# Another static order for the five instruction queues of a fused two-layer attention and MLP kernel

## The chip, the cores and the metric

One core of a Trainium2 chip runs the whole kernel. The metric is the device time of one execution in microseconds (us), as the median of the runs shown. Engines: PE (TensorE, matmuls), PEld (its weight loads), DVE (VectorE), ACT (ScalarE), POOL (GpSimd) and SP (SyncE, which here only issues DMAs; its rows are marked SPq).

## The reference

The input x is 16 sequences of 128 rows by 256 columns (float32). Four blocks are added to it one after the other, each behind a layer norm and a tanh gate:

```python
x = x + tanh(g_xattn[0]) * L0_xattn(layernorm(x), ctx, ctx, mask, Wq, bq, Wk, bk, Wv, bv)  # 16 heads of 8, 256 queries, 256 keys
x = x + tanh(g_ffn[0])   * L0_ffn(layernorm(x))   # the 64 rows with the highest router score per sequence: gelu MLP 256 -> 1024 -> 256
x = x + tanh(g_xattn[1]) * L1_xattn(layernorm(x), ctx, ctx)   # 8 heads of 16, no projections
x = x + tanh(g_ffn[1])   * L1_ffn(layernorm(x))   # silu gate, 256 -> 688 -> 256, weights = lut[index]
```

Both attentions have a softmax over 256 keys. The weights of the last block come as indices into a table of 16 values, so the kernel first builds them ("lut" steps).

## The kernel before, in words

The 16 sequences are worked in 8 pairs, p = 0 to 7. A pair goes through layer 0 attention, MLP 0, layer 1 attention and MLP 1. Each piece of that work is a named step: `exp0.4.15` is step 15 of `exp0` for pair 4 (a missing last number is 0, `0-3` is a run of four). Each engine has its own list of steps, the text `ORDER` (line 113), and `program` (line 100) expands it. An engine runs its list strictly in that order. Between engines there are semaphores: each step waits for the results and the free buffers that it needs. So the lists fix who stands behind whom; the waits fix when each may start.

The steps that the text speaks of, for layer i (0 or 1) and pair p:

- `loadx`, `loadc0`, `loadc1` (SP): loads of x, of the context and mask rows for layer 0, of the context for layer 1.
- `query0`, `key0`, `value0` (PE): projections of layer 0. `splitq`, `splitk` (POOL) cut queries and keys into a high and a low part; `storeq`, `storek` (SP) write them to DRAM and `loadq`, `loadk` (SP) read them back in the layout of the score matmuls (QT and KT, 1 MB each, two buffers).
- `max0`, `max1` (PE and DVE): 8 or 16 tiles of scores, whose row maxima DVE takes (line 1034). `turnmax`, `shift` (PE, ACT, DVE, SP): the maxima are turned and written by DMA into rows of QT, so that the next matmul subtracts them.
- `exp0`, `exp1` (PE and ACT): scores minus maxima, then the exponential (line 886). `exp0.p.k` also computes `max0.(p+1).k`: one PE step gives a tile to ACT and one to DVE, and the next such step waits until both have been read. `pv` (PE) multiplies by the values; `out` (ACT copies, SP stores).
- `gather`, `invert`, `spread`, `resid` (SP and DVE): outputs and softmax denominators are read back, inverted, sent through DRAM to all rows, and the attention is added to x.
- `stats`, `scale`, `router`, `rank`, `onehot`, `pick` (DVE, POOL, PE): layer norm and the choice of rows for MLP 0. `up2`, `bias2`, `square2`, `inner2`, `tanh2`, `gelu2`, `down2`, `half2`, `spread` (the one on PE), `add2`: MLP 0.
- `turn3`, `up3`, `tanh3`, `hidden3`, `down3`, `add3`: MLP 1.

Some waits bind the pairs together. `loadc0.(p+2)` waits for `invert0.p` (mask buffer). `loadk0.(p+2)` and `loadq0.(p+2)` wait for the last `exp0.p` (buffer of QT and KT). `exp0.(p+1).0` waits for `loadk0.(p+2)`, `loadq0.(p+2)` and `shift0.(p+1)`. `gather1` waits for `resid0` of the pair in the stage before (one buffer Oc). `resid1.p.1` waits for `add3.(p-1)` (one buffer x3).

The stretch from `exp0.p.0` to the end of `exp0.p.15` is called score phase p below; the stretch from there to `exp0.(p+1).0` is crossing p. In the order before, score phases run, in us from the start: 73.3 to 104.0, 138.9 to 175.5, 219.5 to 260.1, 302.7 to 343.2, 386.0 to 429.8, 472.5 to 514.6, 555.7 to 595.8 and 615.6 to 650.5. Behind the last one stand layer 1 of pairs 5 to 7 and MLP 0 of pair 7 (the tail).

## Time and profile before

| | |
|---|---|
| median of 3 runs | 818.8 us (814.08, 818.8, 819.33) |
| the profiled execution | 822.82 us, span 821.0 us |
| granted TensorE clock, mean | 0.881 of full speed |
| busy share of the span | PE 79%, PEld 47%, DVE 60%, ACT 37%, POOL 16% |
| chain that ended last, by engine | PE 47%, DMA 16%, DVE 13%, issue 10%, SPq 5%, ACT 5%, POOL 4% |
| DMA | 100.48 MB, mean 122 GB/s |

The chain is followed back from the last instruction, at each step to what released it. "issue" is time in which an engine waited for nothing that the profile shows. The busy shares are averages over all stages, so a change in one stage is to be read from the rows of that stage.

### The profile page before, as it was taken

What the parts mean: (1) busy time and instruction counts of PE and PEld (TensorE: products, weight loads), DVE (VectorE), ACT (ScalarE), POOL (GpSimd) and SP (SyncE); (2) the same over time, 40 slices, a digit from 0 to 9 for tenths busy, and PEclk for the clock granted to TensorE, in tenths of its full rate; (3) what the DMA queues carried; (4) which work ended last, traced back from release to release, by engine and by line L of the source; (5) the groups of instructions that cost most, each with busy time, mean ns of one, the idle gap of its engine ahead of it and who ended that gap; (6) DMA issues with size and microseconds to landing.
All of it is one profiled execution on the core that took longest, in us unless ns stands there. A gap on an engine that the chain in (4) does not pass through costs nothing.

```text
span 821.0 us, 12469 instructions
## 1 busy us (share of the span) xinstructions
...
## 2 busy tenths in 40 slices
...
GB/s 193 276 241 88 102 122 189 75 152 84 212 53 166 84 177 129 120 130 181 125 39 211 162 155 27 203 146 141 46 173 140 76 144 93 47 72 42 53 13 14
DMA packets 63018, 100.48 MB, mean 122 GB/s; under 512 B 10464, under 2 KB 20704, under 8 KB 62960
## 3 DMA queue, kind: packets, MB, share of 16 engines
...
## 4 chain that ended last, share of the span: by engine, by line
PE 47%; DMA 16%; DVE 13%; issue 10%; SPq 5%; ACT 5%; POOL 4%; POOLq 0%; DVEq 0%; ACTq 0%
PE pg L616 18%; PE pv L616 8%; PE pf L616 7%; PE mxp L616 7%; DMA Dc<-recips 5%; DVE mx L1034 5%; ACT P L886 3%; PE exq L616 3%; DMA k_rows<-khl 2%; DMA recips<-Dn 2%; DMA mden<-in_mrow 2%; SPq L545 2%; SPq L570 2%; DMA outputs<-OG 2%; DMA QT<-orows 1%
## 5 line engine op out<-in xcount | busy, mean ns | idle before, releaser
L1034 DVE TENSOR_REDUCE mx<-mxp 128x4 f32<-128x1024 f32 x192 | 234.8, 1223 | 116.5 <-PE mxp L616 113.7
L886 ACT ACTIVATE P<-exq 128x1024 f32<-128x1024 f32 x192 | 196.6, 1024 | 178.0 <-PE exq L616 175.0
L616 PE MATMUL mxp<-KT,QT 26*128 26x256 f32 (+1 forms) x768 | 106.0, 357 | 50.6 <-DVE mx L1034 32.5
L616 PEld LDWEIGHTS mxp<-KT,QT 26*128 26x128 f32 (+1 forms) x768 | 64.5, 206 | 121.8 <-DVE mx L1034 66.1
L616 PE MATMUL pv<-P,V 128*16 128x256 f32 (+1 forms) x1536 | 111.6, 413 | 11.3 <-ACT P L886 10.9
L616 PE MATMUL exq<-QT,KT 28*128 28x256 f32 (+1 forms) x768 | 104.3, 351 | 10.1 <-ACT P L886 8.3
L616 PEld LDWEIGHTS exq<-QT,KT 28*128 28x128 f32 (+1 forms) x768 | 63.7, 203 | 34.2 <-issue 19.9
L1149 DVE SCALAR_TENSOR_TENSOR arena<-arena,pg 128x256 f32<-128x256 f32 (+1 forms) x48 | 20.0, 417 | 87.1 <-ACT arena L920 87.1
L616 PE MATMUL pg<-V,arena 128*128 128x512 bf16 (+1 forms) x279 | 66.9, 370 | 3.0 <-DVE V L984 1.8
L616 PE MATMUL pg<-arena,wg 128*128 128x256 f32 (+1 forms) x192 | 58.3, 430 | 12.7 <-DVE arena L1153 11.7
L1182 POOL TENSOR_TENSOR rstd<-rstd,mhalf 128x2 f32<-128x2 f32 x32 | 23.0, 722 | 254.7 <-DVE rstd L940 254.7
L616 PEld LDWEIGHTS pv<-P,V 128*16 128x16 f32 (+1 forms) x1536 | 38.5, 104 | 53.4 <-ACT P L886 18.6
L616 PE MATMUL pg<-wd,arena 128*128 128x256 f32 x192 | 55.1, 405 | 4.6 <-DVE arena L1153 4.6
L616 PE MATMUL pg<-arena,wu 128*128 128x256 f32 (+1 forms) x192 | 53.9, 405 | 0.0
L616 PEld LDWEIGHTS pg<-arena,wg 128*128 128x128 f32 (+1 forms) x192 | 32.8, 191 | 30.9 <-DVE arena L1153 19.8
L616 PE MATMUL pf<-xsT,w 128*128 128x128 f32 x256 | 43.3, 325 | 0.3 <-DVE zz L1119 0.2
L616 PE MATMUL pf<-w,zz 128*128 128x256 f32 x128 | 37.6, 425 | 4.8 <-DVE zz L1125 4.6
L616 PEld LDWEIGHTS pf<-xsT,w 128*128 128x128 f32 x256 | 38.4, 229 | 5.7 <-issue 1.7
L616 PEld LDWEIGHTS pg<-V,arena 128*128 128x128 bf16 x288 | 25.8, 99 | 32.0 <-issue 4.8
L616 PEld LDWEIGHTS pg<-wd,arena 128*128 128x128 f32 x192 | 32.0, 190 | 17.3 <-DVE arena L1153 6.6
L1189 POOL TENSOR_TENSOR khl<-khl,mrA 128x512 f32<-128x512 f32 x8 | 10.6, 1330 | 181.7 <-ACT khl L862 181.7
L616 PEld LDWEIGHTS pg<-arena,wu 128*128 128x128 f32 (+1 forms) x192 | 34.4, 188 | 10.3 <-issue 1.7
...
## 6 DMA issues: line engine op xcount, KB each, us to landing
...
```

Of the source, the lines that this page charges most:

```text
L545: sp.dma_start(k_rows[i][p % 2][:, L.DH * j:L.DH * j + L.DH, :], f32(khl[i][:, part, :])).then_inc(k_stored[i], 16)
L570: sp.dma_start(f32(QT[i][p % 2][L.KMAX + j::L.ROWS, :, :]), f32(src[0:L.H, :])).then_inc(shift_in_place[i], 16)
L616: return nc.tensor.matmul(o, l, r, start=start, stop=stop, skip_group_check=True)
L886: nc.scalar.activation(P[:, u % PR:u % PR + w, :].rearrange("p u t -> p (u t)"), exq[:, 512 * (u % 2):512 * (u % 2) + 512 * w], ACT.Exp, s ...
L1034: nc.vector.tensor_reduce(mx[i][:, b, :, c:c + 5:4].rearrange("p s u -> p u s"), mxp[:, :].rearrange("p (u s t) -> p u s t", u=2, s=2), AX ...
L1149: nc.vector.scalar_tensor_tensor(out=ga1[0:m, :], in0=th[0:m, c % 2, :], scalar=1.0, in1=pg[0:m, 0:T], op0=ALU.add, op1=ALU.mult).then_inc ...
L1182: nc.gpsimd.tensor_tensor(rstd[i][:, :], rstd[i][:, :], mhalf[:, :], ALU.pow).then_inc(norm_steps[i], 1)
L1189: nc.gpsimd.tensor_tensor(kf, kf, mrA[:, :], ALU.mult).then_inc(k_split[0], 1)
```

## The change

All five lists are replaced. The steps of each engine are the same ones (SP 212, PE 944, ACT 395, DVE 770, POOL 81), each with the same instructions, buffers and waits; only their sequence in each list differs. The new lists come from a search whose step durations have TensorE at full clock throughout. The SP list in full, and of PE and DVE the lines that are spoken of:

```diff
     "sp": """
-        loadc1.0 loadc0.0 loadx.0 loadx.1 loadx.2 storeq0.0 storek0.0 loadq0.0 loadc0.1 loadk0.0 storeq0.1 weights.0 weights.1 weights.2 storek0.1
-        loadq0.1 loadk0.1 shift0.0 weights.3 storeq0.2 out0.0.0-2 loadq0.2 out0.0.3 gather0.0 loadc0.2 invert0.0 spread0.0 loadx.3 storek0.2 shift0.1
-        loadk0.2 storek1.0 storeq0.3 loadk1.0 out0.1.0-1 storeq1.0 out0.1.2 loadq1.0 loadq0.3 out0.1.3 gather0.1 loadc0.3 invert0.1 spread0.1 loadx.4
-        storek0.3 shift0.2 loadc1.1 loadk0.3 shift1.0 storek1.1 storeq0.4 loadk1.1 out0.2.0-1 storeq1.1 out0.2.2 loadq1.1 loadq0.4 out0.2.3 gather0.2
-        out1.0 loadc0.4 invert0.2 spread0.2 out1.0.1 storek0.4 shift0.3 loadx.5 loadc1.2 gather1.0 loadk0.4 shift1.1 storek1.2 invert1.0 loadk1.2
-        spread1.0 storeq0.5 out0.3.0-2 storeq1.2 loadq1.2 loadq0.5 out0.3.3 gather0.3 out1.1 loadc0.5 invert0.3 spread0.3 out1.1.1 loadx.6 storek0.5
-        shift0.4 gather1.1 loadc1.3 add3.0 loadk0.5 shift1.2 invert1.1 storek1.3 spread1.1 storeq0.6 loadk1.3 out0.4.0-2 storeq1.3 loadq0.6 out0.4.3
-        loadq1.3 gather0.4 out1.2 loadc0.6 invert0.4 out1.2.1 spread0.4 storek0.6 shift0.5 loadc1.4 loadx.7 gather1.2 loadk0.6 add3.1 storek1.4
-        shift1.3 invert1.2 loadk1.4 spread1.2 storeq0.7 out0.5.0-2 storeq1.4 loadq0.7 out0.5.3 loadq1.4 gather0.5 out1.3 loadc0.7 invert0.5 spread0.5
-        out1.3.1 storek0.7 shift0.6 loadc1.5 gather1.3 loadk0.7 add3.2 invert1.3 storek1.5 shift1.4 spread1.3 loadk1.5 out0.6.0-2 storeq1.5 loadq1.5
...
+        loadx.0 loadx.1 storeq0.0 loadx.2 storek0.0 loadc0.0 loadc0.1 loadk0.0 loadq0.0 storeq0.1 weights.0 weights.1 weights.2 loadq0.1 storek0.1
+        loadk0.1 shift0.0 storeq0.2 loadc1.0 out0.0.0-1 weights.3 out0.0.2-3 gather0.0 invert0.0 loadc0.2 spread0.0 loadq0.2 loadx.3 storek0.2
+        loadk0.2 shift0.1 storek1.0 loadk1.0 storeq0.3 out0.1.0-1 storeq1.0 loadq1.0 out0.1.2-3 gather0.1 loadq0.3 loadc0.3 invert0.1 spread0.1
+        loadx.4 storek0.3 shift0.2 loadc1.1 loadk0.3 storek1.1 loadk1.1 shift1.0 out0.2.0-1 storeq0.4 storeq1.1 out0.2.2 loadq1.1 out0.2.3 gather0.2
+        loadq0.4 invert0.2 loadc0.4 spread0.2 out1.0.0-1 loadx.5 gather1.0 storek0.4 invert1.0 loadc1.2 shift0.3 spread1.0 loadk0.4 storek1.2
+        storeq0.5 loadk1.2 shift1.1 out0.3 storeq1.2 out0.3.1 loadq1.2 out0.3.2-3 loadq0.5 gather0.3 invert0.3 loadc0.5 spread0.3 storek0.5 loadx.6
+        out1.1 loadk0.5 shift0.4 out1.1.1 gather1.1 loadc1.3 invert1.1 spread1.1 storeq0.6 storek1.3 shift1.2 loadk1.3 out0.4 add3.0 out0.4.1
+        storeq1.3 out0.4.2 loadq1.3 out0.4.3 gather0.4 loadc0.6 invert0.4 spread0.4 loadq0.6 out1.2 storek0.6 loadx.7 out1.2.1 shift0.5 loadk0.6
+        loadc1.4 gather1.2 invert1.2 storek1.4 spread1.2 loadk1.4 out0.5 add3.1 out0.5.1 shift1.3 storeq0.7 out0.5.2-3 storeq1.4 gather0.5 loadq1.4
+        invert0.5 loadc0.7 spread0.5 out1.3 loadq0.7 storek0.7 out1.3.1 shift0.6 gather1.3 loadk0.7 invert1.3 spread1.3 loadc1.5 storek1.5 add3.2
...
     "pe": """
...
-        max1.2.6 down3.0.4-5 turnmax0.4 down3.0.6-8 max1.2.7 down3.0.9 values1.2 down3.0.10-11 turnmax1.2 query0.6 rank.3 query0.6.1 exp0.4 pick.3
-        exp0.4.1 up2.3.0-1 pv0.4 exp0.4.2 up2.3.2-3 exp0.4.3 up2.3.4-6 pv0.4.1 exp0.4.4 up2.3.7 exp0.4.5 down2.3.0-2 exp0.4.6 down2.3.3 pv0.4.2
...
-        max1.3.6-7 turnmax1.3 rank.4 query0.7 exp0.5 query0.7.1 exp0.5.1 pick.4 pv0.5 exp0.5.2 up2.4.0-2 exp0.5.3 up2.4.3 pv0.5.1 exp0.5.4 up2.4.4-7
...
-        down3.3.0-1 exp1.4.6 pv1.4.2 max1.5.3 down3.3.2 exp1.4.7 down3.3.3 max1.5.4 down3.3.4 exp0.7 pv1.4.3 max1.5.5 down3.3.5 exp0.7.1 down3.3.6-7
...
-        down3.4.11 down2.7.0-3 max1.6.4-5 down2.7.4-7 max1.6.6 spread.7.0-1 max1.6.7 turnmax1.6 turn3.5 values1.7 up3.5 exp1.6 up3.5.1 exp1.6.1
...
+        down3.0.11 max1.2.7 turnmax0.4 pv1.1.2-3 pick.3 values1.2 up2.3.0-3 turnmax1.2 exp0.4 up2.3.4-7 exp0.4.1 query0.6.0-1 exp0.4.2 down2.3.0-1
...
+        up3.1.8-9 exp1.2.7 max1.3.6 turnmax0.5 pv1.2.2-3 values1.3 max1.3.7 up3.1.10-11 turnmax1.3 rank.4 down3.1.0-1 exp0.5 down3.1.2 exp0.5.1 pick.4
...
+        up3.3.8-9 exp1.4.6 pv1.4.2 max1.5 up3.3.10 exp1.4.7 max1.5.1 up3.3.11 exp0.7 pv1.4.3 max1.5.2 exp0.7.1 down3.3.0-2 max1.5.3 exp0.7.2 pv0.7
...
+        down2.7.2 max1.6.5 down3.4.4-5 max1.6.6 down2.7.3-5 max1.6.7 down2.7.6-7 down3.4.6 turnmax1.6 down3.4.7-11 spread.7.0-1 exp1.6.0-1 values1.7
...
+        turnmax1.7 turn3.6 exp1.7 up3.6.0-1 exp1.7.1-2 up3.6.2-3 exp1.7.3 pv1.7 exp1.7.4 up3.6.4-5 exp1.7.5 pv1.7.1 exp1.7.6 up3.6.6-7 exp1.7.7
+        pv1.7.2-3 up3.6.8-11 down3.6.0-11 turn3.7 up3.7.0-11 down3.7.0-11""",
...
     "dve": """
...
-        stats1.4.1 add3.1 stats1.4.2 max1.3.7 scale1.4 stats0.7 router.4 stats0.7.1 router.4.1 stats0.7.2 router.4.2 shift1.3 scale0.7 onehot.4
...
-        stats3.5 half2.7 max1.6.6 stats3.5.1 add2.7 max1.6.7 stats2.7 stats3.5.2 stats2.7.1-2 scale3.5 scale2.7 shift1.6 hidden3.5.0-5 max1.7.0-1
...
+        max0.3.10 scale2.1 max0.3.11-15 max1.1.0-1 invert0.2 max1.1.2-5 resid0.2.0-1 max1.1.6 stats1.2.0-1 value0b.4 stats1.2.2 invert1.0 stats0.5
+        shift0.3 scale1.2 stats0.5.1 router.2 max1.1.7 stats0.5.2 router.2.1-2 scale0.5 onehot.2.0-1 shift1.1 onehot.2.2-5 resid1.0.0-1 stats3.0
...
+        max1.3.7 scale1.4 router.4 hidden3.1.10 router.4.1-2 stats0.7 hidden3.1.11 onehot.4.0-3 max0.6 onehot.4.4 stats0.7.1 onehot.4.5 max0.6.1-2
...
+        max1.6.5 gelu2.7.1 max1.6.6-7 half2.7 shift1.6 resid1.5 add3.4 resid1.5.1 stats3.5.0-2 add2.7 scale3.5 stats2.7.0-2 scale2.7 hidden3.5.0-7
...
```

## Rows read from the trace of the kernel before

**Rows 1.** Windows of five score phases: bounds, length, busy us (instructions) per engine, clock, DMA

```profile
138.90:175.50 36.60, 35.62 (x340) 19.81 (x345) 27.20 (x42) 19.60 (x23) 6.66 (x7) 0.97 0.30 98
219.50:260.10 40.60, 30.96 (x293) 17.97 (x292) 23.59 (x29) 19.74 (x24) 6.50 (x8) 0.75 0.32 98
386.00:429.80 43.80, 38.58 (x329) 24.74 (x329) 29.09 (x41) 21.28 (x28) 7.02 (x8) 0.83 0.27 85
472.50:514.60 42.10, 36.19 (x324) 22.00 (x324) 28.83 (x44) 21.66 (x28) 8.95 (x10) 0.84 0.24 87
555.70:595.80 40.10, 36.59 (x337) 23.84 (x337) 29.93 (x51) 21.49 (x29) 7.11 (x8) 0.89 0.24 85
```

**Rows 2.** Windows of five crossings, the same columns (PE, PEld, DVE, ACT, POOL, clock, DMA)

```profile
175.50:219.50 44.00, 20.76 (x97) 12.64 (x93) 24.41 (x48) 5.33 (x8) 9.06 (x10) 0.58 0.49 153
260.10:302.70 42.60, 24.84 (x181) 14.53 (x181) 23.53 (x49) 13.95 (x18) 6.72 (x7) 0.66 0.50 163
...
429.80:472.50 42.70, 31.19 (x224) 17.73 (x220) 25.29 (x55) 14.55 (x20) 6.76 (x7) 0.88 0.62 186
514.60:555.70 41.10, 31.13 (x230) 18.57 (x226) 23.94 (x44) 14.89 (x20) 6.10 (x6) 0.90 0.62 188
595.80:615.60 19.80, 17.24 (x155) 10.04 (x151) 10.65 (x15) 11.43 (x14) 1.90 (x2) 1.00 0.58 172
```

**Rows 3.** Timeline of the DMA queue in crossing 4: start, us, queue, line, operation

```profile
433.26 0.33 SPq L577 DMA_DIRECT2D outputs<-OG  x1
436.06 0.37 SPq L558 DMA_DIRECT2D QT<-q_rows  x1
439.43 0.59 SPq L587 DMA_DIRECT2D Dn<-outputs  x1
...
456.53 1.86 SPq L545 DMA_DIRECT2D k_rows<-khl  x3
...
458.94 2.94 SPq L570 DMA_DIRECT2D QT<-orows  x2
...
464.76 0.39 SPq L565 DMA_DIRECT2D KT<-k_rows  x1
```

**Rows 4.** DMA landings of tile KT: from issue to landing, over all 16 loads

```profile
DMA to landing us min/median/max: 5.5/6.7/8.5
```

**Rows 5.** Timeline of the DMA queue in crossing 1, around the gather of pair 1

```profile
176.90 0.93 SPq L558 DMA_DIRECT2D QT<-q_rows  x2
178.59 0.33 SPq L577 DMA_DIRECT2D outputs<-OG  x1
186.74 0.59 SPq L587 DMA_DIRECT2D Dn<-outputs  x1
```

**Rows 6.** Timeline of the DMA queue in crossing 2, around the gather of pair 2

```profile
257.75 2.81 SPq L558 DMA_DIRECT2D QT<-q_rows  x2
264.62 0.33 SPq L577 DMA_DIRECT2D outputs<-OG  x1
268.58 0.59 SPq L587 DMA_DIRECT2D Dn<-outputs  x1
```

**Rows 7.** Timeline of DVE: waits in score phase 4 and crossing 4, in square brackets

```profile
394.60 0.69 DVE L1048 TENSOR_TENSOR Oc<-Oc,Dc 128x512 f32<-128x512 f32 x1 [3.64 <-DMA Dc<-recips]
...
466.44 0.75 DVE L933 BATCH_NORM_STATS2 stat<-xin 128x6 f32<-128x256 f32 x2 [2.84 <-DMA xin<-in_x]
```

**Rows 8.** Timeline of PE and DVE in the tail, around MLP 0 of pair 7

```profile
678.07 1.00 PE L616 MATMUL pf<-oh,xnm 128*128 128x64 f32 x8
...
700.39 1.73 PE L616 MATMUL pf<-y,ohT 64*128 64x256 f32 x4
...
702.16 0.75 DVE L1139 SCALAR_TENSOR_TENSOR x<-pf,tg,x 128x512 f32<-128x512 f32 x1
```

**Rows 9.** Timeline of DVE near the end: the last residual of layer 1

```profile
779.00 0.69 DVE L1048 TENSOR_TENSOR Oc<-Oc,Dc 128x512 f32<-128x512 f32 x1 [1.66 <-DMA Dc<-recips]
783.46 0.75 DVE L1156 SCALAR_TENSOR_TENSOR xnf<-pg,tgx,x 128x512 f32<-128x512 f32 x1 [3.78 <-PE pg L616]
```

214 lines of the change are left out of this document (103 added, 111 removed).

## The prediction

> **What bounds the kernel now.** I first cut the span into score phases and crossings, because the only freedom of the change is what stands where in the lists, and the pairs are tied together by waits. The windows show two kinds of stretch. In a score phase [rows 1] PE is busy 31 to 39 us of 37 to 44, and DVE 24 to 30; each `exp0` step hands one tile to DVE and one to ACT and can't repeat before both are read, so what the lists put between two such steps, on PE or on DVE, lengthens the phase. In a crossing [rows 2] PE is busy only 21 to 31 us of 41 to 44, and the clock falls to 0.58. So a crossing is not set by PE's work. The DMA queue's timeline shows by what [rows 3]: the store of the last outputs goes out at 433.26, the gather that waits for it at 439.43, the split keys of pair 6 are stored at 456.53, the maxima at 458.94, the keys are read back from 464.76. A KT load lands 6.7 us after its issue in the median [rows 4], which is 471.5, and the window of crossing 4 ends at 472.5 [rows 2], when `exp0.5.0` starts. Gather, inversion, `loadc0`, projection, split, store and load thus form a chain of some 42 us that hangs on the wait of `loadc0.(p+2)` for `invert0.p`. Phase plus crossing is the period of one pair, 83 to 87 us; the change can only shorten the phases by moving work out of them, or the links of the chain by what SP and DVE are made to do first.
>
> **The change part by part.** Negative is faster. The steps are the same, so what PE, DVE, ACT and POOL do in total costs nothing; only position counts.
>
> *Score phases.* In phase 4 the new list has run `pick.3` and `up2.3.0-3` before `exp0.4.0`, in the crossing's idle PE, and leaves four `up3.1` steps and one `pv0.4` to after it; two halves of `query0.6` come in. By the instructions of these steps (9, 16, 16, 16 out, 4 in) that is 53 matmuls fewer at 38.58/329 = 0.117 us [rows 1], or 6.2 us of PE. DVE also stood 3.64 us for the spread reciprocals of layer 1 in this phase [rows 7]; in the new list `invert1.1` and `resid1.1` are further apart from its start, behind six maxima. The bounds are 0 and the whole distance to phase 1, the quickest that holds an MLP 0: 43.8 - 36.6 = 7.2. I take -6, nearest to the matmul count. In phase 5 ten `down3.1` steps come in and `turn3.2`, four `up3.2` and one `pv0.5` go: 14 matmuls fewer at 0.112 us, -1.6, but DVE gets `add3.1`, `scale0.7`, `shift1.3` and `invert1.2` and loses four `hidden3`: 0, bounds -2 and +3. In phase 6, 18 matmuls go at 36.59/337 = 0.109 us, 2.0 us: -1, bounds -2 and +2. Phases 0 to 3: 0. Sum -7.
>
> *Crossing 1.* The output store takes 186.74 - 178.59 = 8.15 us until the gather goes, with two 1 MB QT loads issued 1.7 us ahead of it [rows 5]. In crossing 2 the two loads are 6.9 us ahead and the same link takes 3.96 us [rows 6]. The new list puts `loadq0.3` behind `gather0.1`; the other load stays. Between 0 and -4.2; as the moved megabyte now stands ahead of `loadc0.3`, I take -3.
>
> *Crossing 2.* SP now has `gather1.0`, `invert1.0` and `spread1.0` ahead of `loadk0.4`, and `gather1.0` even ahead of `storek0.4`; DVE has `invert1.0` ahead of `shift0.3` and `router.2`. The wait for pair 0's outputs and reciprocals is thus queued in front of the keys. `invert0.2` comes two maxima earlier in return. Bounds -3 and +8 (two DMA round trips like the 3.96 us link); taken +1, since the KT load also waited for its own stored rows before.
>
> *Crossings 0 and 3.* `loadk0` moves ahead of `shift0`: the shift's 2.94 us of issue [rows 3] now follow a load that waits for its rows. Bounds 0 and +6 each; against this `gather0.0` and `gather0.3` lose a QT load in front. Taken +1 and 0.
>
> *Crossing 4.* The link of the store is 439.43 - 433.26 = 6.17 us [rows 3]; `loadq0.6` moves behind `spread0.4`, so I put it nearer to the 3.96 us: -2. `loadk0.6` goes 8.23 us after `storek0.6` [rows 3]; `loadc1.4` and `gather1.2` move behind it, 464.76 - 461.88 = 2.9 us at most with `loadx.7`: -1. DVE stood 2.84 us for `xin` ahead of `router.4` [rows 7]; `stats0.7` now follows the router, -1 of it, as KT would have held the phase anyway. Sum -4, bounds -8 and 0.
>
> *Crossing 5.* `loadq0.7` and `loadq1.4` both move behind `gather0.5`, -3 by the same link; but `storeq1.4` now stands ahead of that gather and waits on POOL's `splitq1.4`, which hangs on MLP 0 of pair 4, now ending one step before the phase does: +1. Sum -2, bounds -4 and +5.
>
> *Crossing 6.* Here no keys are needed, and PE is busy 17.2 of 19.8 us [rows 2]. Of five `max1.5` tiles three move into phase 7, where PE's work otherwise stays the same. -2, bounds -4 and +1.
>
> *Start.* `loadq0.0` moves behind `loadk0.0` and `loadc0.1`; it lands later by up to one load (6.7 us [rows 4]), and the table-building matmuls fill most of that: +1, bounds -1 and +4.
>
> *Tail.* From `pick.7` to `add2.7` it takes 702.16 - 678.07 = 24.1 us [rows 8], on the way to the last pair's layer 1. `spread.7`, at 700.39, stood ahead of `max1.6.7`; now it stands behind that, `turnmax1.6` and five `down3.4` steps, and on DVE `add2.7` stands behind `resid1.5`, `add3.4` and `stats3.5`: +5, bounds 0 and +8. At the very end DVE had the attention of pair 7 divided by 779.69 and then waited 3.78 us for `down3.6`, to 783.46 [rows 9]; the new list starts `turn3.6` three `exp1.7` steps earlier and leaves two gate-and-up pairs behind the last of them in place of three. Up to -3.8, taken -3. Sum +2.
>
> Total: -7 +1 -3 +1 +0 -4 -2 -2 +1 +2 = -13 us against the profiled 822.82 us, which is 4.0 above the median. On the median: 818.8 - 13 = 806.
>
> **The rivals.** *Nothing nets.* The megabytes of a crossing stay the same, so a load moved off one link lies on the next: the crossings' -9 vanish, half of the phases' -7 comes back through DVE, and tail and start stay at +3: -0.5, 818. For it: the DMA share is 0.62 in crossings 4 and 5 [rows 2], their highest. Against it: the two links of 8.15 and 3.96 us [rows 5, 6].
>
> *The key loads queue behind layer 1 (slower).* SP waits in order. If `spread1.0` in crossing 2 and `gather1.3` in crossing 5 have not been released when the keys are ready, or `shift0` lands behind KT in crossings 0 and 3, `exp0` starts late: 8 + 4 us, and 3 to 6 us twice, 18 to 24 in all, with the crossings' gains gone. With the phases' -7 and tail and start +3 that is +14 to +20: 835. It decides as soon as `loadk0.(p+2)` goes more than 8.2 us after its `storek0`, which is today's distance [rows 3].
>
> *The clock rises with the filling.* It is 0.97 in phase 1, 0.75 in phase 2 after a crossing in which PE was busy 21 of 44 us, and 0.89 in phase 6 [rows 1, 2]; the levels are 1.2 and 2.4 GHz. If the new lists kept PE at work and phases 2, 4, 5 and 6 fell to phase 1's 36.6 us, they would give 4.0 + 7.2 + 5.5 + 3.5 = 20.2, 13 more than the -7 above: 793. Against it: the long idle before phase 2 stays. The Trainium skill, "TensorE: Matmul & The Clock Gate", section "What's actually happening", says that the throttled state is the default and that activity releases it; by that, full-clock durations are no property of a step but of its surroundings, and lists made with them would be wrong exactly in the crossings. The trace agrees with its 0.58. By the rule alone the terms that move PE work into a crossing (`up2.3.0-3`) would stand at half speed, and 806 would become about 808.
>
> That the change does not do what it says is excluded for the order, which is all that it is; that TensorE is at full clock throughout is not so now.
>
> **How the numbers follow.** Forecast (806, own range 798 to 813) 0.41; nothing nets 0.28; key loads queue 0.21; clock rises 0.10. Over 1% is under 810.6 or over 827. Faster: 0.9 of the first and all of the last, 0.47; same: the rest of the first and nearly all of the second, 0.31; slower 0.22. From 790 to 832 the range leaves out half of the slower rival and a part of the clock's.
>
> **What would show it.** Right: phase 4 under 40 us; the store-to-gather link in crossings 1 and 4 at 4 to 5 us; crossing 4 under 40 us; `add2.7` 28 us or more behind `pick.7`; DVE's wait before the last `add3.6` gone. Wrong: `loadk0.4` or `loadk0.7` 10 us or more behind their `storek0`, or crossings that stay at 42 us while DMA waits only change their names.

## The result: faster, by twice what was forecast

The median went from 819.07 us (four runs, 814.08 to 826.19) to 793.35 us (791.72 to 795.11), a ratio of 0.968 [0.9605, 0.9755]. The profiled execution took 791.72 us, its span is 789.9 us and its mean granted clock 0.896 (before 822.82, 821.0 and 0.881). So 25.7 us were gained on the medians and 31.1 us between the two profiled spans; 13 were forecast. Stretch by stretch, in us, phases as `exp0.p.0` to the end of `exp0.p.15`, in the two profiled executions (bounds finer than the tenth of a microsecond at which the windows are cut):

| stretch | before | after | change | predicted |
|---|---|---|---|---|
| start | 73.3 | 70.1 | -3.2 | +1 |
| score phases 0, 1 | 30.8, 36.6 | 32.0, 38.4 | +3.0 | 0 |
| score phases 2, 3 | 40.5, 40.5 | 35.0, 38.1 | -7.9 | 0 |
| score phase 4 | 43.8 | 33.7 | -10.1 | -6 |
| score phases 5, 6 | 42.1, 40.1 | 36.0, 35.1 | -11.1 | -1 |
| score phase 7 | 34.9 | 30.9 | -4.0 | not costed |
| crossing 0 | 34.9 | 45.3 | +10.4 | +1 |
| crossings 1, 2, 3 | 44.0, 42.6, 42.9 | 39.7, 41.9, 40.1 | -7.8 | -2 |
| crossing 4 | 42.7 | 34.6 | -8.1 | -4 |
| crossings 5, 6 | 41.1, 19.8 | 45.8, 22.8 | +7.7 | -4 |
| tail | 170.6 | 170.3 | -0.3 | +2 |

In these two executions the phases lost 30.0 us where 7 were forecast; the crossings together gained nothing (+2.2). These are the windows of the kernel after that answer to [rows 1] and [rows 2], with crossing 0 and phase 7 added (bounds, length, busy us and instructions of PE, PEld, DVE, ACT, POOL, then the clock, the DMA share and GB/s):

```profile
102.10:147.40 45.30, 31.17 (x163) 15.47 (x161) 22.30 (x76) 5.60 (x10) 5.08 (x5) 0.89 0.51 126
147.40:185.80 38.40, 35.97 (x331) 18.96 (x335) 28.68 (x41) 20.06 (x24) 10.26 (x11) 0.96 0.33 103
185.80:225.60 39.80, 22.60 (x123) 12.80 (x119) 24.00 (x51) 4.06 (x6) 7.09 (x7) 0.67 0.53 164
225.60:260.60 35.00, 27.53 (x281) 16.76 (x284) 23.82 (x28) 20.48 (x26) 8.72 (x10) 0.84 0.34 112
...
380.70:414.30 33.60, 27.24 (x280) 15.80 (x284) 27.18 (x39) 20.80 (x26) 11.31 (x12) 0.90 0.53 159
414.30:448.90 34.60, 28.54 (x234) 17.40 (x230) 24.11 (x51) 14.80 (x22) 4.19 (x4) 0.94 0.62 192
448.90:485.00 36.10, 35.10 (x313) 22.27 (x317) 27.31 (x38) 20.17 (x25) 8.30 (x9) 0.87 0.28 88
485.00:530.80 45.80, 36.50 (x252) 21.85 (x251) 26.95 (x61) 14.98 (x22) 7.57 (x8) 0.92 0.58 179
530.80:565.90 35.10, 33.53 (x324) 21.29 (x327) 29.63 (x41) 21.34 (x28) 6.37 (x7) 0.96 0.31 92
...
588.70:619.60 30.90, 30.52 (x279) 19.25 (x278) 20.90 (x49) 20.88 (x27) 5.99 (x7) 1.00 0.37 114
```

The PE column tells most. Over phases 2 to 7, by these windows and those of the phases between them, PE had 1896 matmuls and 210.0 us of work in 241.9 us before, and 1793 matmuls and 188.2 us of work in 208.8 us after. The 33.1 us less split into three: 103 matmuls fewer at 0.111 us are 11 us; the remaining 1793 took 0.1049 us in the mean in place of 0.1107, which is 10 us; PE's idle time in the phases fell from 31.9 to 20.6 us, which is 11. Most of the 103 are one product: `pv0.p.6` now stands behind `exp0.p.15`, where PE waits for the last exponential anyway. (Put back alone, in a run below, it brings 75 of them back.) The prediction had not seen it.

Not all of the 33.1 us is the order's. Two kernels of the experiments leave the lists of before as they are inside the phases ("Q loads later in before" and the extra products in before), and three those of after (`weights.3` early, the extra products in after, `invert0` late). With one profiled execution of each, by windows:

| score phase | before and two kernels with its phases | after and three kernels with its phases |
|---|---|---|
| 2 | 39.2 to 40.6 | 34.7 to 35.4 |
| 3 | 38.5 to 40.5 | 37.0 to 38.1 |
| 4 | 40.1 to 43.8 | 32.8 to 36.0 |
| 5 | 38.7 to 42.1 | 36.0 to 36.6 |
| 6 | 40.1 to 41.2 | 35.1 to 35.5 |
| 7 | 33.4 to 34.9 | 30.9 to 34.4 |
| sum | 241.9 (before), 232.7, 232.1 | 208.8 (after), 213.7, 214.5, 212.0 |

By the kernels beside them the six phases lost 18 to 21 us, not 33. The 10 us of quicker matmuls go with that: the mean is 0.107 us in the two kernels and 0.1065 to 0.1084 in the three. The 103 matmuls (11 us) and 8 or 9 us of PE's idle time (28.7 and 30.0 in the two, 20.1 to 21.2 in the three) stay. So phases 2 and 6 lost some 5 us each, phase 5 at least 2, phase 4 between 4 and 11, and phases 3 and 7 little that is sure. A change of a single phase by 2 or 3 us in one run below is no more than such executions differ.

Where the idle time went is in PE's waits over phases 2 to 6 and the crossings between them (us, times, longest). Before:

```profile
PE mxp L616 <- DVE mx L1034: 17.9, 21, 2.1
...
PE pv L616 <- ACT P L886: 10.9, 13, 1.2
```

After, the first kind is still there; of the second 0.5 us are left:

```profile
PE mxp L611 <- DVE mx L1029: 16.9, 27, 1.8
```

The second kind is a product that stands directly behind its own exponential's step. In phase 2 of the kernel before it looks like this (PE's timeline; idle time before an instruction in square brackets):

```profile
247.44 0.58 PE L616 MATMUL mxp<-KT,QT 26*128 26x256 f32 x2 [1.31 <-DVE mx L1034]
...
249.40 1.91 PE L616 MATMUL pv<-P,V 128*16 128x256 f32 x16 [1.16 <-ACT P L886]
251.23 0.58 PE L616 MATMUL mxp<-KT,QT 26*128 26x256 f32 x2
...
253.35 0.58 PE L616 MATMUL mxp<-KT,QT 26*128 26x256 f32 x2 [1.32 <-DVE mx L1034]
```

One **beat**, from one `exp0` step to the next, takes 3.8 us when the product waits for ACT and runs inside it (247.44 to 251.23), and the next one, with nothing in it, still takes 2.1, because DVE's maximum (1.23 us) must end first. In that empty beat the product would have run beside the maximum. Of the 90 beats of phases 2 to 7 before, 21 take 3 us or more (16 and 15 in the two kernels with its phases); after it is 10 (12, 12 and 11 in the three).

In the crossings the first links shrank, as was said (4 to 5 us was the forecast for crossings 1 and 4). This is the DMA queue in crossing 4 of the kernel after, the answer to [rows 3]:

```profile
417.22 0.32 SPq L572 DMA_DIRECT2D outputs<-OG  x1
420.80 0.59 SPq L582 DMA_DIRECT2D Dn<-outputs  x1
...
424.60 0.38 SPq L467 DMA_DIRECT2D ctx<-in_ctx  x1
...
434.84 3.23 SPq L540 DMA_DIRECT2D k_rows<-khl  x3
...
440.89 1.48 SPq L565 DMA_DIRECT2D QT<-orows  x2
443.24 0.38 SPq L560 DMA_DIRECT2D KT<-k_rows  x1
```

Store to gather is 3.6 us in place of 6.17, and 5.4 in crossing 1 in place of 8.15 [rows 5]; the key load goes 8.4 us behind the key store, as before. In the tail `add2.7` (674.31) now stands 28.4 us behind `pick.7` (645.96), as forecast, in place of 24.1 [rows 8], and DVE's wait before the last `add3.6` is 0.52 in place of 3.78 [rows 9], with a longer one for the reciprocals ahead of it:

```profile
751.00 0.69 DVE L1043 TENSOR_TENSOR Oc<-Oc,Dc 128x512 f32<-128x512 f32 x1 [4.91 <-DMA Dc<-recips]
752.22 0.75 DVE L1151 SCALAR_TENSOR_TENSOR xnf<-pg,tgx,x 128x512 f32<-128x512 f32 x1 [0.52 <-PE pg L611]
```

Crossing 0 is what went against the forecast. SP has `weights.3` (1 MB of weights, and five more DMAs of 128 to 256 KB, 2.1 MB in all) between the stores `out0.0.1` and `out0.0.2`:

```profile
93.58 0.44 SPq L522 DMA_DIRECT2D w<-in_L_ffn_w  x1
...
98.48 8.57 SPq L572 DMA_DIRECT2D outputs<-OG  x2
119.82 0.58 SPq L582 DMA_DIRECT2D Dn<-outputs  x1
```

The last store is issued by 107.05 and the gather that waits for its landing goes at 119.82, 12.8 us later.

### The profile page after: what moved, and what is told of

Its sections match the earlier page's. It is cut to its first block, busy times and chain, and to the rows that moved or that the text cites. A ratio compares the mean times of both kernels' runs of the same rounds, so it can differ in the third digit from the quotient of the medians.

```text
span 789.9 us, 12486 instructions
## 1 busy us (share of the span) xinstructions
PE 647.1 (82%) x4840; PEld 383.9 (49%) x4840; DVE 495.5 (63%) x954; ACT 298.8 (38%) x404; POOL 130.5 (17%) x144
## 3 DMA queue, kind: packets, MB, share of 16 engines
q1 hardware_dynamic: 62960, 99.68, 41.1%
## 4 chain that ended last, share of the span: by engine, by line
PE 52%; DVE 19%; DMA 11%; issue 10%; ACT 4%; SPq 2%; POOL 2%; POOLq 0%; DVEq 0%; ACTq 0%
PE pg L611 19%; PE mxp L611 9%; PE pv L611 9%; PE pf L611 9%; DVE mx L1029 7%; PE exq L611 4%; DMA outputs<-OG 3%; DMA QT<-orows 2%; PE pa L611 2%; ACT P L881 2%; DMA Dc<-recips 2%; DMA Dn<-outputs 1%; DVE stat L928 1%; DMA recips<-Dn 1%; DVE zz L1120 1%
## 5 line engine op out<-in xcount | busy, mean ns | idle before, releaser
L611 PE MATMUL pv<-P,V 128*16 128x256 f32 (+1 forms) x1536 | 108.7, 407 | 1.6 <-ACT OG L890 0.8
L611 PE MATMUL pg<-V,arena 128*128 128x512 bf16 (+1 forms) x288 | 69.7, 378 | 0.3 <-ACT wg L848 0.3
L1144 DVE SCALAR_TENSOR_TENSOR arena<-arena,pg 128x256 f32<-128x256 f32 (+1 forms) x48 | 20.1, 419 | 78.4 <-ACT arena L915 78.4
L1177 POOL TENSOR_TENSOR rstd<-rstd,mhalf 128x2 f32<-128x2 f32 x32 | 22.8, 715 | 262.6 <-DVE rstd L935 262.6
L611 PE MATMUL pg<-wd,arena 128*128 128x256 f32 x192 | 59.7, 438 | 5.3 <-DVE arena L1148 5.3
L611 PEld LDWEIGHTS pv<-P,V 128*16 128x16 f32 (+1 forms) x1536 | 39.0, 105 | 45.3 <-issue 17.4
L611 PE MATMUL pg<-x,arena 128*128 128x512 bf16 (+1 forms) x144 | 37.2, 385 | 11.1 <-DVE x L979 10.4
L611 PEld LDWEIGHTS pg<-wd,arena 128*128 128x128 f32 x192 | 35.8, 208 | 19.7 <-issue 7.7
L915 ACT ACTIVATE arena<-pg 128x256 f32<-128x256 f32 (+1 forms) x48 | 18.4, 383 | 71.0 <-PE pg L611 71.0
L611 PEld LDWEIGHTS pg<-arena,wg 128*128 128x128 f32 (+1 forms) x192 | 32.4, 188 | 26.3 <-DVE arena L1148 15.7
L611 PE MATMUL pf<-xsT,w 128*128 128x128 f32 x256 | 41.7, 319 | 0.9 <-DVE zz L1114 0.7
L611 PEld LDWEIGHTS pg<-V,arena 128*128 128x128 bf16 x288 | 26.7, 101 | 30.9 <-issue 6.6
L611 PEld LDWEIGHTS pf<-xsT,w 128*128 128x128 f32 x256 | 36.7, 224 | 6.1 <-issue 2.1
```

The source lines that it names most:

```text
L611: return nc.tensor.matmul(o, l, r, start=start, stop=stop, skip_group_check=True)
L915: nc.scalar.activation(th[0:OM[k], k % 2, :], pg[0:OM[k], 0:T], ACT.Tanh, scale=0.5).then_inc(silu_tanh, 1)
L1144: nc.vector.scalar_tensor_tensor(out=ga1[0:m, :], in0=th[0:m, c % 2, :], scalar=1.0, in1=pg[0:m, 0:T], op0=ALU.add, op1=ALU.mult).then_inc ...
L1177: nc.gpsimd.tensor_tensor(rstd[i][:, :], rstd[i][:, :], mhalf[:, :], ALU.pow).then_inc(norm_steps[i], 1)
```

## The experiments

Every run was timed beside the kernel before. Medians are those of the run; ratios are to the kernel before on the same chip, whose medians were 817 to 821 us in all runs. Phases and crossings are of the profiled execution. Changes of phases and crossings are against the profiled execution of before or of after, unless the three or two kernels of the table above are named. Diffs show one phase where the same edit is made in several.

### Where the products stand

**Late products in the lists of before**

```diff
-  exp0.2.8 spread.1.0-1 exp0.2.9 pv0.2.4 exp0.2.10-11 pv0.2.5 exp0.2.12-13 pv0.2.6 exp0.2.14-15
+  exp0.2.8 pv0.2.3 spread.1.0-1 exp0.2.9-10 pv0.2.4 exp0.2.11-12 pv0.2.5 exp0.2.13-14 pv0.2.6 exp0.2.15
```

> The lists of before, with one edit: 25 of the steps pv0 and pv1 in score phases 2 to 6, those that stood directly behind the step whose exponential they read, go behind the next exp0 step (on ScalarE an out0 or out1 likewise where it has to). Theory A (PE waits in its own order for a fresh exponential, then runs the product before it may feed ScalarE again): phases 2 to 6 lose 2 to 5 us each, together 10 to 20 us, the crossings stay, total 800 to 810 us. Theory B (the phases of after are shorter because the granted clock is higher in them): the order inside a phase gives nothing, phases within 1 us each, total 816 to 822. Theory C (only the spread of the up and down products over the phases counts): the same as B, since those steps don't move here.

Measured: 820.0 us, ratio 1.0042 [0.9992, 1.0093]. Theory A missed its total. Phase 2 lost 4.0 us, as it said (36.5; the two kernels with before's phases have 39.2 and 40.6), but phases 3 to 6 changed by +0.5, -1.4, -2.6 and +0.8 (against the two kernels by +2.4 to +2.5, +1.9 to +2.3, +0.6 to +0.8 and -0.3 to +0.3). The wait for the exponential did vanish (10.9 to 0.7 us), but the other kind grew by 6.8:

```profile
PE mxp L620 <- DVE mx L1038: 24.7, 29, 1.7
```

Where it went is in phase 4, PE's timeline:

```profile
387.33 2.08 PE L620 MATMUL pf<-xsT,w 128*128 128x128 f32 x8
389.33 0.58 PE L620 MATMUL mxp<-KT,QT 26*128 26x256 f32 x2
...
390.06 1.91 PE L620 MATMUL pv<-P,V 128*16 128x256 f32 x16
391.90 1.92 PE L620 MATMUL pf<-xsT,w 128*128 128x128 f32 x8
395.54 0.39 PE L620 MATMUL mxp<-KT,QT 26*128 26x256 f32 x2 [1.72 <-DVE mx L1038]
```

The product was put in front of two `up2` steps, and that beat became 6.2 us (389.33 to 395.54). What the beat ahead gained, this one lost. It is not PE that ended it, though: PE was done at 393.82 and waited for DVE's maximum, and that stands in DVE's list behind `resid1.1`, which waited for the reciprocals of layer 1:

```profile
392.87 0.69 DVE L1052 TENSOR_TENSOR Oc<-Oc,Dc 128x512 f32<-128x512 f32 x1 [4.21 <-DMA Dc<-recips]
...
394.27 1.22 DVE L1038 TENSOR_REDUCE mx<-mxp 128x4 f32<-128x1024 f32 x1
```

The kernel before has the same wait in phase 4 ([rows 7], 3.64 us), and in phases 3, 5, 6 and 7 it stands for these reciprocals for 0.9, 1.7, 2.5 and 5.6 us. In phases 2 to 7 of after DVE never does, as `resid1` comes later in its list or the reciprocals earlier. That is a rival for a part of what phases 4 to 7 gained, and no run tests it alone.

**The opposite edit in the lists of after**

```diff
-  exp0.4.6 down2.3.5-7 exp0.4.7 spread.3 pv0.4.2 exp0.4.8 spread.3.1 pv0.4.3 exp0.4.9-11 pv0.4.4
+  exp0.4.6 down2.3.5-7 exp0.4.7 spread.3 pv0.4.3 exp0.4.8 spread.3.1 exp0.4.9 pv0.4.4 exp0.4.10-11 pv0.4.5
```

> The lists of after, with one edit: 42 steps pv0 in score phases 2 to 7 go back directly behind the step whose exponential they read, as most stand in before (18 steps out0 of ScalarE one exponential later). Theory A (late pv0 is what shortened the phases): phases 2 to 7 grow by 2 to 5 us each, together 12 to 25 us, total 805 to 818 us. Theories B and C (clock, or the spread of the up and down products): phases within 1 us each, total 791 to 796.

Measured: 820.4 us, ratio 1.005 [1.0003, 1.0098]: the whole gain was gone. Phases 2 to 7 grew by 5.2, 6.9, 5.2, 4.0, 4.9 and 5.8 us. In the lists of after, where the products stand is worth as much as the whole gain. But it is no return to the places that before has: this edit puts all 42 products into the beat of their own exponential, and before has 22 of them there (all seven in phase 2, none in phase 7). The next two runs split the 42 products.

```diff
-  exp0.2.14-15 pv0.2.6
+  exp0.2.14 pv0.2.6 exp0.2.15
```

> The lists of after, with one edit: in score phases 1 to 7 the step pv0.p.6, which after has behind the last exponential step exp0.p.15, goes back in front of it, where before has it. Putting 42 products back cost 27 us; this tells which of them count. Theory A1 (the seventh product fills the wait for the last exponential, about 1 us of ScalarE and 1.1 to 1.9 us of PE in each phase): each of seven phase-crossing pairs grows by 1 to 1.9 us, total 800 to 807 us. Theory A2 (the other products, which stall PE within the phase, are what counts): pairs within 0.5 us, total 791 to 796.

Measured: 799.4 us (790.9 to 801.8), ratio 0.9778 [0.9733, 0.9824]. By the medians the seventh product is worth some 6 us, though the intervals overlap (0.9733 and 0.9755). The total lies just under A1's 800 to 807, and above A2. Where the 6 us lie isn't shown: in the profiled execution, of 790.89 us, the seven phases grew by 7.2 and the crossings shrank by 5.3, and phases 2 to 7 take 213.8 us, no more than in the three kernels with after's phases.

```diff
-  exp0.2.9 spread.1.0-1 exp0.2.10 pv0.2.3-4 exp0.2.11-13 pv0.2.5 exp0.2.14-15
+  exp0.2.9 spread.1.0-1 pv0.2.4 exp0.2.10-11 pv0.2.5 exp0.2.12-15
```

> The lists of after, with one edit: 36 steps pv0.p.0 to pv0.p.5 in score phases 2 to 7 go back directly behind the step whose exponential they read (18 steps out0 one exponential later); pv0.p.6 stays behind the last exponential step. Theory A2 (these stall PE): phases 2 to 7 grow by 2.5 to 5 us each, total 808 to 820. Theory A1 (only the seventh product counted): total 791 to 798.

Measured: 816.93 us, ratio 0.9965 [0.9928, 1.0002]. Phases 2 to 7 grew by 25.7 us in sum (20 to 23 against the three kernels with after's phases). Of the two groups it is the six products inside the phase that count, theory A2. But the waits for an exponential rose by only some 8 us in its trace, and these products had been put behind other steps of the beat: two things were changed at once, the wait and the crowding.

**Crowded beats without the wait, and even beats in before.** For these two the beats were reckoned in list order, as their texts say.

```diff
 # after, crowded
-  exp0.4.8 spread.3.1 pv0.4.3 exp0.4.9-11 pv0.4.4 exp0.4.12 pv0.4.5 exp0.4.13 turn3.1
+  exp0.4.8 spread.3.1 exp0.4.9-10 pv0.4.3-4 exp0.4.11-13 turn3.1 exp0.4.14 pv0.4.5
 # before, even
-  exp0.4.8 down2.3.7 pv0.4.3 up3.1 exp0.4.9 spread.3 up3.1.1 exp0.4.10 pv0.4.4 spread.3.1
+  exp0.4.8 down2.3.7 up3.1 exp0.4.9 spread.3 up3.1.1 exp0.4.10 pv0.4.3 spread.3.1
```

> The lists of after, with one edit: the products pv0.p.0 to pv0.p.5 of phases 2 to 7 go into beats that are full already, always with at least one exponential step between them and their own (pv0.p.6 stays outside). Theory of the beats: a crowded beat costs as much as a wait; reckoned, phases 2 to 7 grow from 218.8 to 232.2 us, total 803 to 815. Rival (only a product that directly follows its exponential costs): phases within 3 us in sum, total 791 to 797.

Measured: 828.71 us, ratio 1.0165 [1.0077, 1.0254], above both ranges. More than the reckoning: phases 2 to 7 grew by 47 us, 17.7 of them in phase 7, whose clock fell to 0.71. In phase 4 one such beat, 401.38 to 407.60:

```profile
401.38 0.38 PE L615 MATMUL mxp<-KT,QT 26*128 26x256 f32 x2
...
403.61 1.20 PE L615 MATMUL pv<-P,V 128*16 128x256 f32 x16 [1.72 <-ACT OG L894]
404.74 2.93 PE L615 MATMUL pf<-w,zz 128*128 128x256 f32 x6
407.60 0.47 PE L615 MATMUL mxp<-KT,QT 26*128 26x256 f32 x2
```

Here the product waits for the output copy ahead of it, not for its exponential, which had been taken long before. So crowding costs without that wait, and it brings waits of other kinds (6.9 us for `OG` in all).

> The lists of before, with one edit: the products pv0.p.0 to pv0.p.6 of phases 2 to 7 stand one to three exponential steps behind their own, each in the beat (from one exponential step to the next) that has room for it on PE; pv0.p.6 goes behind the last step in phases 3 to 7; out0 on ScalarE follows. Reckoned beat by beat in list order (0.5 us for an exponential step, 1.06 a product, 0.7 to 1.2 other steps; a step waits for the exponential and the maximum of the one before, 1.02 and 1.28 us), phases 2 to 7 come to 233.6 us for before, 231.2 for the earlier edit that gained nothing, and 218.1 for this one, 218.8 for after. Theory of the beats: phases 2 to 7 lose 12 to 18 us in sum, total 803 to 810. Rival (VectorE's own order or the clock sets before's phases, and PE's order cannot help there): phases lose less than 5, total 815 to 821.

Measured: 830.09 us, ratio 1.0196 [1.0129, 1.0263], above both ranges. Phases 2 to 7 take 230.6 us. That is 11.3 less than in the profiled execution of before (reckoned -15.5), but only 1.5 and 2.1 less than in the two kernels that leave its phases alone: phase 2 is clearly shorter (35.3), phases 3 and 5 are not (41.5 each). And crossings 2 to 6 grew by 4.7, 7.0, 3.7, 1.5 and 2.9 us. Of that crossing 2 says little: in the run with `up3` moved out of phases 3 to 5, which is like before up to its end, it takes 46.2 us. These are its windows of phase 2, crossing 3 and phase 4:

```profile
216.50:251.80 35.30, 28.86 (x293) 17.09 (x292) 23.44 (x28) 19.60 (x24) 6.50 (x8) 0.84 0.34 104
...
340.70:390.60 49.90, 35.52 (x241) 20.75 (x236) 27.82 (x58) 15.24 (x20) 9.20 (x9) 0.80 0.50 160
390.60:429.40 38.80, 34.16 (x317) 22.51 (x319) 28.62 (x41) 21.14 (x28) 6.87 (x8) 0.90 0.29 93
```

In crossing 3 the gather went 8.8 us after the last store (6.2 before), with two QT loads issued 1.0 us ahead of that store (3.7 before). That is read from the trace alone; why the crossings paid was not tested.

Reckoned and measured, phases 2 to 7 in us, one profiled execution each (no reckoned value stood on record ahead of the runs with `pv0.p.6` in, `pv0.p.0-5` back and all back):

| lists | reckoned | measured |
|---|---|---|
| before | 233.6 | 241.9 (232.7 and 232.1 in the two kernels with its phases) |
| before, products late | 231.2 | 239.7 |
| before, products even | 218.1 | 230.6 |
| after | 218.8 | 208.8 (212.0 to 214.5 in the three kernels with its phases) |
| after, `pv0.p.6` in | 223.0 | 213.8 |
| after, `pv0.p.0-5` back | 233.5 | 234.5 |
| after, all back | 239.2 | 240.8 |
| after, crowded | 232.2 | 256.2 |

Within the lists of after the sign and the order hold, but for the crowded one; the sizes are off by up to a factor of two (three and a half when crowded). Within the lists of before they are not shown: against 232.7 and 232.1 the late products made the phases longer, and the even ones gained 2 us where 15.5 were reckoned. From before to after the reckoning gives 14.8 us, measured are 33.1 in the two profiled executions and 18 to 21 by the kernels beside them. It knows neither DVE's other steps, such as the wait of `resid1`, nor the clock.

### How much work a phase holds

**Eight steps into phase 4 of after**

```diff
-  down3.0.4-5 value0.5.1 down3.0.6-10 exp1.1.7 rank.3 down3.0.11 max1.2.7 ... exp0.4 up2.3.4-7 exp0.4.1
+  value0.5.1 exp1.1.7 rank.3 max1.2.7 ... exp0.4 down3.0.4-6 up2.3.4-7 exp0.4.1 down3.0.7-9 query0.6.0-1 exp0.4.2 down3.0.10-11
```

> The lists of after, with one edit: eight steps down3.0.4 to down3.0.11 go from crossing 3 into the first three exponential steps of score phase 4, and add3.0 of VectorE behind max0.5.3. They take about 0.75 us each. Theory D (PE work inside a phase costs its full length, in a crossing nothing, so that what after moved out of phase 4 is what shortened it): phase 4 grows by 5 to 7 us, crossing 3 shrinks by less than 2, total 797 to 800. Rival (phase 4 is paced by ScalarE and VectorE, and its PE has room for 6 us): phase 4 grows by less than 2, total 791 to 795.

Measured: 794.57 us, ratio 0.9691 [0.965, 0.9732]. Phase 4 grew by 1.8 us, crossing 3 shrank by 2.4, crossing 4 grew by 5.0. Theory D is refuted for this phase: PE had 6.4 us of idle time in it, and three kernels that leave it alone have 32.8 to 36.0 us where this one has 35.5. (The beat reckoning of later, 6 us, fails here as well.)

**`up3` out of phases 3 to 5 of before**

```diff
-  exp0.4.11 up3.1.2-3 exp0.4.12 pv0.4.5 exp0.4.13 pv0.4.6 exp0.4.14 up3.1.4-5 exp0.4.15 exp1.2 pv0.4.7 up3.1.6
+  exp0.4.11-12 pv0.4.5 exp0.4.13 pv0.4.6 exp0.4.14-15 exp1.2 pv0.4.7 up3.1.2-3
```

> The lists of before, with one edit: in score phases 3, 4 and 5 all steps up3 but the first two go behind the phase, into crossings 3 to 5 (with their tanh3 on ScalarE and hidden3 on VectorE, and down3 spaced behind them). Ten to eleven steps of 1.1 to 2 us leave the phases. Theory D (PE work inside a phase costs its full length, in a crossing nothing): phases 3 to 5 lose 3 to 6 us each, the crossings stay within 1 us, total 803 to 810. Rival (the phases are paced by the chain exponential, product, next scores, whatever else PE does): phases within 1.5 us each, total 816 to 822. Second rival (the crossings have no room, 10 us of PE idle each being held in pieces by DMA): what the phases lose the crossings gain, total 815 to 825.

Measured: 853.72 us, ratio 1.0331 [1.0267, 1.0395], outside all three. Phases 3 to 5 lost 1.5, 4.3 and 3.5 us and crossings 3 to 5 grew by 15.2, 8.4 and 7.0. Against the two kernels with before's phases the three phases moved by less than 1.1 us (39.0, 39.5 and 38.6 for 38.5 to 38.6, 40.1 to 40.5 and 38.7 to 38.9): taking these steps out of the phases did not shorten them, as the first rival said. With `up3` and its silu ahead of them in PE's and DVE's lists, `invert0.3` began at 362.4 and `key0.5` at 378.2 (before 358.0 and 364.3). So PE is idle in a crossing, but steps put ahead of the key projection went with a later projection and a longer crossing.

**Both edits**

> The lists of before with both earlier edits: the products pv0 behind the next exponential step (alone: phases 3 to 5 changed by +0.5, -1.4, -2.6 us), and the steps up3 of phases 3 to 5 moved out into the crossings (alone: -1.5, -4.3, -3.5 us; the crossings grew by 15, 8 and 7 us for it, which will stay). Two-limits theory (a phase lasts as long as the longer of PE's own work and the loop exponential, product, next scores): the edits together give more than their sum, phases 3 to 5 at 33 to 37 us each, that is -4 to -8 each. Rival (the two just add): phases at 39.5, 38, 36 us, and the product's place counts only in the lists of after for a reason not yet named. The total is no verdict on either; 840 to 850 is expected from the crossings.

Measured: 846.52 us, ratio 1.0235 [1.0079, 1.039]. Phases 3 and 5 came to 38.3 and 38.4 us, phase 4 to 43.1 at a clock of 0.74. No phase comes to the 33 to 37 us of the two-limits theory, and the edits give no more than their sum. What was tested next was the distribution over the beats.

### The crossings

**`weights.3` early in after**

```diff
-  loadk0.1 shift0.0 storeq0.2 loadc1.0 out0.0.0-1 weights.3 out0.0.2-3 gather0.0
+  loadk0.1 shift0.0 weights.3 storeq0.2 loadc1.0 out0.0.0-3 gather0.0
```

> The lists of after, with the step weights.3 of SP put back where before has it, directly behind shift0.0, so that its loads no longer stand between the attention outputs out0.0.1 and out0.0.2. If these loads are what held the landing of out0.0.3 for 14.5 us: the link of crossing 0 falls to 4 to 6 us, crossing 0 from 45 to 35 to 38 us, total 783 to 787. Rival: the megabyte loads somewhere and delays what stands there, here the storeq0 and storek0 of the start or the first gather: crossing 0 gains 8 and the start or phase 0 loses as much, total 790 to 795.

Measured: 781.75 us, ratio 0.9609 [0.9536, 0.9682]. Crossing 0 fell to 32.4 us, a little more than the first of the two expectations had it, and the gather goes 1.8 us after the last store's issue has ended (106.75), in place of 12.8:

```profile
94.51 12.24 SPq L576 DMA_DIRECT2D outputs<-OG  x4
108.51 0.57 SPq L586 DMA_DIRECT2D Dn<-outputs  x1
```

The start took 1.2 us more. In all six other runs that keep `weights.3` late crossing 0 is 45.3 to 47.2 us, in the two others that have it early 32.5 and 34.1.

**Q loads later in before**

```diff
-  loadq1.0 loadq0.3 out0.1.3 gather0.1 loadc0.3
+  loadq1.0 out0.1.3 gather0.1 loadq0.3 loadc0.3
```

> The lists of before, with one edit: the five QT loads loadq0.3 to loadq0.7 that stood on SP between the attention outputs and the gather of crossings 1 to 5 go behind them, to places as late as after has them. If the link (last output issued to its gather issued) is on the path, as the prediction's crossing terms had it: each of five crossings loses 2 to 4 us, total 803 to 810. Rival (nothing nets): the QT load stands in front of the next key load or its column indices instead and what the link gains the chain from index load to key load loses: crossings within 1 us, total 815 to 821.

Measured: 820.24 us, ratio 0.9994 [0.9939, 1.0049]. The rival holds. The links did shrink (to 4.6, 2.1, 4.6, 2.1 and 3.4 us), and DVE took them back. In crossing 4 the gather goes at 433.18 (DMA queue) ...

```profile
433.18 0.59 SPq L591 DMA_DIRECT2D Dn<-outputs  x1
...
443.21 0.39 SPq L476 DMA_DIRECT2D ctx<-in_ctx  x1
```

... but DVE's list has the inversion behind the last `hidden3`, and so it and the context load, which waits for it, come 9 and 10 us later:

```profile
441.99 0.41 DVE L1157 TENSOR_TENSOR arena<-arena,pg 48x256 f32<-48x256 f32 x1
442.32 0.54 DVE L1071 RECIPROCAL Dn<-Dn 128x64 f32<-128x64 f32 x1
```

**`invert0` late in after.** The counter-test moves that one DVE step in crossings 1 and 4:

```diff
-  max1.3.0-1 invert0.4 hidden3.1.4-5 max1.3.2-4
+  max1.3.0-1 hidden3.1.4-5 max1.3.2-3 invert0.4 max1.3.4
```

> The lists of after, with one edit: on VectorE the step invert0 (the reciprocals, on which the next load of context waits) goes three maxima later in crossing 1 and two later in crossing 4, where before has it late too. Theory (what the earlier gathers gain counts only because invert0 stands early in VectorE's list; moving five gathers earlier in the lists of before gave nothing as invert0 stood behind hidden3 and max1 there): the load of context goes with it, crossing 1 grows by 3 to 5 us and crossing 4 by 3 to 5, total 798 to 803. Rival (the chain through invert0 has slack): crossings within 1 us, total 791 to 796.

Measured: 800.72 us, ratio 0.9771 [0.9693, 0.985], in the range of the theory, though the interval still overlaps that of after. Crossing 1 grew by 5.2 and crossing 4 by 6.8 us (3 to 5 each were expected; in the runs on the lists of after that leave them alone they are 38.8 to 40.7 and 34.0 to 34.8 us). From gather to context load in crossing 4 it is now 8.6 us (429.19 to 437.80), in place of 3.8:

```profile
429.19 0.60 SPq L586 DMA_DIRECT2D Dn<-outputs  x1
...
437.80 0.39 SPq L471 DMA_DIRECT2D ctx<-in_ctx  x1
```

**Crossing 5 loosened**

```diff
 # sp
-  gather1.3 loadk0.7 invert1.3
+  loadk0.7 gather1.3 invert1.3
 # pe
-  rank.5 down3.2.2-3 max1.4.7 down3.2.4-6 exp0.6 turnmax1.4
+  rank.5 max1.4.7 exp0.6 turnmax1.4 down3.2.2-6
```

> The lists of after with the weights early (781.75 us), and crossing 5 loosened: gather1.3 behind loadk0.7 on SP, invert1.3 behind onehot.5.3 on VectorE, and down3.2.2 to down3.2.6 behind the first exponential step of phase 6. In that kernel exp0.6.0 started the moment down3.2.6 ended, 8.3 us after the load of its keys. If PE's list and that load hold crossing 5: it shrinks from 45 to 40 to 42 us, phase 6 grows by 1 to 2, total 777 to 780. Rival (the keys land later than that anyway, or phase 6 pays for what it takes over): total 780 to 784.

Measured: 783.66 us, ratio 0.9544 [0.9437, 0.9651]. Crossing 5 fell from 45.2 to 42.1 us and phase 6 rose from 35.3 to 40.6: the rival, phase 6 pays.

### The clock

**Extra products in crossings 1 and 2**, in the lists of after with the weights early:

```diff
+                elif name == "hold":
+                    ...
+                    mm((pf, pg)[p - 1][:, 0:T], ident[:, :], w1[:, 0, 0:T])
```

> The lists of after with the weights early (the kernel of 781.75 us), and 20 extra products of 128x256 on PE in each of crossings 1 and 2, put into its idle stretches (their results are overwritten; nothing else changes). They ask whether the granted clock, 0.66 and 0.62 there and 0.84 in score phase 2 between them, costs time. Clock theory (the third rival of the prediction): clock over 0.9 in crossing 1, phase 2 and crossing 2; PE's 27 us of work in phase 2 shorten to 24, crossings by 1 to 3 each, total 773 to 778. Rival (phase 2 is paced by ScalarE and VectorE, the crossings by transfers): the clock rises and the time stays, total 780 to 785, or the extra products stand in the way and it is 784 to 790.

Measured: 775.76 us (770.6 to 783.1), ratio 0.943 [0.9334, 0.9527], the best of all kernels here. The clock of the two crossings rose from 0.66 and 0.62 to 0.90 and 0.90, and they shrank by 1.6 and 2.1 us. The total lies in the clock theory's range, but phase 2 between them stayed at 0.84, with 28.1 us of PE work where that theory had 24, and is 35.4 us long (34.9 without). Against the kernel without them, 781.75, the intervals barely part (0.9527 and 0.9536): some 6 us may be theirs, of which the two crossings show 3.7.

**The same in before**

> The lists of before, and 59 extra products of 128x256 on PE in the idle stretches of crossings 1 and 2, where the granted clock is 0.58 and 0.66 (their results are overwritten). It asks how much of the 25.7 us is the clock, whose mean is 0.881 in before and 0.896 in after. In the lists of after the same (20 plus 20 passes) raised the crossings' clock from 0.66 and 0.62 to 0.90 and took about 6 us. Clock theory: the mean clock comes to 0.90 or more and the time to 800 to 810. Rival (the crossings are set by transfers, the phases by their beats): 814 to 822 at the higher clock.

Measured: 817.56 us, ratio 1.0003 [0.9953, 1.0054], at a mean clock of 0.900 to 0.917. The rival: the clock rises and the time stays. Crossing 1 and phase 2, to be held against [rows 1] and [rows 2]:

```profile
173.80:216.80 43.00, 32.59 (x169) 21.75 (x165) 25.26 (x48) 5.33 (x8) 9.05 (x10) 0.92 0.49 155
216.80:257.40 40.60, 30.88 (x293) 17.81 (x292) 23.59 (x29) 19.76 (x24) 6.36 (x7) 0.76 0.32 104
```

The crossing went from 0.58 to 0.92 and is 1.0 us shorter; the phase behind it kept its length, and its clock to 0.01.

## Why the prediction was wrong

**The step that failed** is the terms of the score phases, "Phases 0 to 3: 0. Sum -7.", with 0 for phase 5, -1 for phase 6 and phase 7 not costed at all: they were sized too small. Phase 2 lost some 5 us for 0, phase 6 some 5 for -1 and phase 5 at least 2 for 0; the phases together gave -30.0 in the two profiled executions, and phases 2 to 7 gave -18 to -21 by the kernels with the same phases. Those 11 to 14 us beyond the -7 are about what the forecast missed on the medians (25.7 for 13). The opening had the rule, that what the lists put between two `exp0` steps lengthens the phase, but the terms were made from whole phases: instructions in, instructions out. Only MLP steps and two single `pv0` were counted. Overlooked were that `pv0.p.6` leaves every phase from 1 to 7 (some 6 us by the medians, not clear of the noise), and that the other six products of a phase stand in other beats.

What the runs show in its place is sure for phase 2. In before all its products stand in the beat of their own exponential. Moved out of it, in the lists of before, the phase falls from 39.2 to 40.6 us to 36.5 and 35.3; put back into it, in the lists of after, it rises from 34.7 to 35.4 us to 40.2 and 39.7. For the other phases it is shown in the lists of after alone: with the six products put into the beats of their exponentials the kernel takes 816.93 us in place of 793.35, with the same number of products in the phase. Since before has only part of them there, and moving them in its lists gained nothing that is sure in phases 3 to 7, how much of the gain of phases 4 to 6 is the products', and how much DVE's wait for reciprocals that is gone, stays open. Phase 4's -6 (measured -10.1, -4 to -11 with the other kernels) was near, but by some luck: it was sized from its 53 matmuls (49 by the windows), and eight steps put back into it cost 1.8 us, so their number alone was not it.

**Crossing 0, +1:** it was +10.4, since the move of `weights.3` was not read; early again, it gives back 11.6 us.

**The links, -9 in the crossings:** each shrank (to 5.4 and 3.6 us in crossings 1 and 4, for the 4 to 5 forecast), and without crossing 0 the crossings gave -8.2. But not by the links. Five of them shortened alone are worth nothing (ratio 0.9994), as the rival "nothing nets" had it, though by DVE's list and not by the megabytes; it is with DVE's `invert0` moved forward that they count (7 us by the medians for two crossings). The prediction saw `invert0.2` two maxima earlier and gave it no term of its own. Crossings 5 and 6, -2 each, came to +4.7 and +3.0.

**Start +1, tail +2:** -3.2 and -0.3. The two moves in the tail went as said.

**The rivals.** The slower one stayed a matter of one crossing: the key load went 8.3, 8.4 and 9.7 us behind its store in crossings 2, 4 and 5, over its point of 8.2, and of these only crossing 5 grew. "The clock rises with the filling" named the time, 793, and not the cause: a clock raised by 0.34 and 0.17 of full speed in two crossings moves neither the total of before nor phase 2, and the mean matmul of phases 2 to 7 costs the same in kernels with before's phases (0.107 us) and with after's (0.1065 to 0.1084). The Trainium skill, "TensorE: Matmul & The Clock Gate", section "Why this matters for your kernels", advises against idle stretches between bursts of matmuls, as the clock falls back in them. The fall is in the windows (0.58); that avoiding it in the crossings saves time is not, for before (817.56 against 817.26).

**Open** is why moving products in the lists of before shortened phase 2 alone, and what DVE's wait for the reciprocals of layer 1 costs: no run moves `resid1` by itself. Open is also why crossings 3 and 4 grew with the even beats of before (49.9 and 46.5 us; in the two kernels with before's phases 42.0 to 43.6 and 41.4 to 41.7), and which part of crossing 4's -8.1 is `invert0`'s alone.
